# Vector-engine order in a delta-rule layer, and fewer stored copies for the attention that follows, in a two-layer decoder on one core

## The chip, the cores and the metric

The kernel runs on one core of a Trainium2 chip. The core has five engines with instruction streams of their own: PE (TensorE, matrix products into PSUM; PEld is its weight load), DVE (VectorE), ACT (ScalarE), POOL (GpSimd) and SP (SyncE, which here issues most transfers). Each engine takes its instructions strictly in order and waits on semaphores that other engines or transfers raise. Sixteen DMA engines move data between HBM and SBUF. The metric is the device time of one execution in microseconds (us); the time before is the median of 3 runs.

## The reference, cut to what matters

The program computes six layers on `x` of shape (4, 512, 512): a selective scan, a quantized linear layer, a mixture of experts, a gated delta rule (16 heads of 128), a cross-attention (32 heads of 16) and a ternary feed-forward layer. The change touches the delta rule and the cross-attention:

```python
def step(S, inp):                       # delta rule, one token; S is 128 x 128 for each head
    qt, kt, vt, gt, bt = inp
    S = S * jnp.exp(gt)[..., None]
    vd = (vt - jnp.einsum('bhkv,bhk->bhv', S, kt)) * bt[..., None]
    S = S + kt[..., None] * vd[:, :, None, :]
    return (S, jnp.einsum('bhkv,bhk->bhv', S, qt))
# q, k, v are causal 4-tap convolutions of x @ W with a SiLU; q and k are normalized to length one

q = apply_axial_rope((x @ Wq).reshape(b, n, 32, 16), pos_map)      # cross-attention
k = apply_axial_rope(k, ctx_pos_map)
logits = jnp.einsum('bqhd,bkhd->bhqk', q, k) * scale
w = jax.nn.softmax(logits, axis=-1)
attn = jnp.einsum('bhqk,bkhd->bqhd', w, v)
```

## The kernel before

The phases run one after the other, each in a block of its own; `PHASES` lists them.

**The delta rule (`delta_heads`).** The work is cut into 64 units, one for each batch and head, each with 512 tokens in 4 chunks of 128. A unit passes through four stages: `front` (projections, convolutions, the decay, the key's normalization, and seven "levels" of products within a chunk), `middle`, `late` (the inverse of a triangular matrix) and `back` (the state carried from chunk to chunk). `pipeline` writes them out in rounds: round i does `front` of unit i, `late` of unit i - 2 and `back` of unit i - 3. A round has 27 slots, and in each slot the stages are written in the order `back`, `late`, `middle`, `front`. Every engine gets its list by the same loop, so a constant such as `CONV_V_SLOTS` sets only where an engine's instruction stands among that engine's own. Nothing is reordered at run time. Rounds 3 to 63, 61 in all, hold both a `front` and a `back`.

`back` is one chain through three engines. For chunk c: PE multiplies the last state (L2225, from_state), DVE subtracts (L2095, rhs), PE multiplies by the inverse (L2233), ACT copies (L1946, vd), PE makes the new state's increment and the output (L2237, L2241, L2242, to_state), DVE updates the state (L2101 for chunk 0, L2103 for chunks 1 and 2). On PE the chain of chunk 3 stands ahead of the first level product of `front` (L2164), which also waits for the last tap of the convolution of v and for the normalized key. From L2164 on PE, DVE and POOL pass the levels to each other. The convolution of v is one ACT operation (L1910, the last tap with bias) and three DVE taps (L2000), each on 128x512 elements; `k_scale` comes from ACT (L1902), and the multiplication of the key by it is L2037.

**The cross-attention.** `project_qkv` makes the rotated q and k and splits each into 3 parts of type bf16 (`PARTS = 3`). The score product needs the sum over 8 pairs of parts, `PART_PAIRS`; 8 pairs of 16 dimensions fill the 128 rows of one matrix product. For each of the 4 batches POOL makes parts 1 and 2 (L2405, L2408), then issues the stores to `parts_dram` (L2413): one of 512 KB for q and for k of each of the 8 pairs. ACT may write part 0 for batches 2 and 3 only when the stores before have landed (L2436), and POOL waits for all of them at the end. `attend` then runs over 128 heads: SP loads `q_stack` and `k_stack` of a head (L2585), 128 rows of 1 KB each, into one of 4 buffers (`RING = 4`), as soon as the products that read the buffer last are done; PE, DVE and ACT compute the scores, the softmax and the weighted sum.

The lines that decide the places:

```python
CONV_V_SLOTS = (8, 8, 9)
RHS_SLOTS, STATE_SLOTS, KEY_SLOT = (0, 3, 6, 8), (2, 5, 7), 7
for at, pair in enumerate(PART_PAIRS):                      # POOL, for w in q, k
    pool.dma_start(g["parts_dram"][w, at, ...], parts[:, half, w, pair[w], :, :])
```

## Time and profile before

| | |
|---|---|
| median of 3 runs | 6177.26 us (6175.43 to 6183.02) |
| the profiled execution | 6183.02 us, its span 6181.4 us |
| busy: PE, DVE, ACT, POOL | 4972.5, 3916.5, 2733.2, 2091.4 us |
| delta rule | its first product (L2141) starts at 1757.4 us of the span, its last rhs (L2095) at 4899.4 us |
| attention | the first store of parts starts at 5037.2 us, the block of the 128 heads at 5214.0 us; its last score product (L2612) at 5837.9 us |

The profile is of one execution. "Busy" counts an engine's own instructions; the granted clock (PEclk) is that of PE as a share of full speed, where 1.00 stands for 2.4 GHz and 0.50 for 1.2 GHz. In a timeline each row has the start in us, the length in us, the engine, the line, the operation with output and inputs, and in brackets how long the engine had been idle and who released it. Transfers have rows of their own in the view of the DMA queues: a DMA is cut into packets, and besides the packets of data there is a small one from each DMA engine that took part.

### The profile page before, as it was taken

Reading aid. Unit: us, or ns where it says so; the run is one execution under the profiler, and the core shown is the slowest. Engines: PE = TensorE matmul, PEld = TensorE weight load, DVE = VectorE, ACT = ScalarE, POOL = GpSimd, SP = SyncE. Lnnn points to the kernel's source line nnn. Section 1 sums busy time; section 2 is a strip of 40 time slices with the busy share of each in tenths; the row PEclk is TensorE's granted clock in tenths of the full one; section 3 lists DMA queues with packets and bytes.
Section 4 is the critical chain, followed back from the end, with each engine's and each line's share of the span. In section 5 each row is a group of like instructions: output and inputs, shape, how many; then the busy total and the mean of one; then the engine's idle time right before and its main releaser. Section 6 shows DMA issues by size and latency. Waiting matters only on the chain. (4 is left out here: it accounts for less than half of the span.)

```text
span 6181.4 us, 82487 instructions
## 1 busy us (share of the span) xinstructions
PE 4972.5 (80%) x24879; PEld 3272.6 (53%) x24965; DVE 3916.5 (63%) x6588; ACT 2733.2 (44%) x4960; POOL 2091.4 (34%) x2663
## 2 busy tenths in 40 slices
PE   5788747999577888888888888888888665888856
PEld 3566534555245666666666666666666432444423
DVE  4677663222347777777777777777777344888756
ACT  5555351111124444544444444544454212777732
POOL 2455400110234544445444454454544144000100
PEclk8899878999779999999999999999999887999989
DMA  2011005344321111111111111111111034111110
GB/s 59 28 28 29 21 21 193 102 141 154 124 64 55 37 42 37 48 54 44 42 41 48 50 46 40 47 42 41 45 46 30 13 129 136 55 54 53 44 56 27
DMA packets 355561, 365.98 MB, mean 59 GB/s; under 512 B 100192, under 2 KB 253280, under 8 KB 353920
## 3 DMA queue, kind: packets, MB, share of 16 engines
q1 hardware_dynamic: 335472, 286.73, 15.7%
q0 software_dynamic: 19744, 74.99, 3.5%
q8 instruction: 176, 2.88, 0.2%
q14 instruction: 169, 1.38, 0.1%
HBM read 264.76 MB, written 96.86 MB: 59 GB/s over the span
## 5 line engine op out<-in xcount | busy, mean ns | idle before, releaser
L1811 POOL TENSOR_TENSOR delta_rule_suffix<-delta_rule_suffix,delta_rule_prefix 128x256 f32<-128x256 f32 x448 | 499.0, 1114 | 1192.4 <-ACT delta_rule_prefix L1905 767.6
L2152 PE MATMUL delta_rule_proj<-delta_rule_hT,delta_rule_w_qkv 128*128 128x512 f32 x1024 | 468.1, 600 | 0.0
L2176 PE MATMUL delta_rule_level<-delta_rule_qk_second,delta_rule_k_first 128*128 128x128 f32 x3072 | 426.0, 283 | 51.5 <-DVE delta_rule_L_small L1984 40.1
L2176 PEld LDWEIGHTS delta_rule_level<-delta_rule_qk_second,delta_rule_k_first 128*128 128x128 f32 x3072 | 386.1, 195 | 100.0 <-issue 77.9
L481 DVE TENSOR_TENSOR_SCAN scan_hs<-scan_decay,scan_inp 128x512 f32<-128x512 f32 x256 | 308.5, 1216 | 196.2 <-PE scan_inp L543 90.5
L315 POOL TENSOR_TENSOR scan_hc<-scan_hs,scan_c_rows 128x512 f32<-128x512 f32 x256 | 334.5, 1312 | 283.8 <-DVE scan_hs L481 267.8
L1802 POOL TENSOR_TENSOR delta_rule_k_first<-delta_rule_qk,delta_rule_suffix 128x256 f32<-128x256 f32 x384 | 304.7, 793 | 321.4 <-PE delta_rule_level L2164 289.7
L2053 DVE TENSOR_TENSOR delta_rule_prefix<-delta_rule_prefix 128x256 f32<-128x256 f32 x448 | 286.8, 640 | 134.0 <-PE delta_rule_level L2164 95.0
L1995 DVE TENSOR_TENSOR delta_rule_qk_second<-delta_rule_qk,delta_rule_prefix 128x512 f32<-128x512 f32 x448 | 339.6, 758 | 47.5 <-issue 12.1
L1939 ACT ACTIVATE delta_rule_R<-delta_rule_inv 128x512 f32<-128x512 f32 x192 | 114.7, 597 | 571.1 <-PE delta_rule_inv L2211 571.1
L2000 DVE SCALAR_TENSOR_TENSOR delta_rule_qk<-delta_rule_proj,delta_rule_conv_w,delta_rule_qk 128x511 f32<-128x511 f32 (+2 forms) x384 | 287.3, 748 | 109.2 <-ACT delta_rule_qk L1882 82.3
L2660 DVE TENSOR_REDUCE attend_top<-attend_scores 128x1 f32<-128x512 f32 x512 | 327.2, 680 | 42.6 <-DMA scan_c_rows<-bc_dram 42.6
L2694 ACT ACTIVATE attend_probs<-attend_scores,attend_top 128x512 f32<-128x512 f32 x512 | 346.0, 686 | 5.3 <-DVE attend_top L2660 5.3
L543 PEld LDWEIGHTS scan_inp<-scan_b_diag,scan_duT 128*128 128x128 f32 x2048 | 277.6, 199 | 112.6 <-issue 107.9
L553 PE MATMUL scan_y_ps<-scan_hc,main_ident 128*128 128x512 f32 x512 | 274.3, 618 | 66.7 <-POOL scan_hc L315 66.5
L2152 PEld LDWEIGHTS delta_rule_proj<-delta_rule_hT,delta_rule_w_qkv 128*128 128x128 f32 x1024 | 186.1, 191 | 229.6 <-issue 188.6
L2620 PEld LDWEIGHTS attend_turned<-main_ident,attend_probs 128*128 128x128 f32 x2048 | 229.5, 141 | 112.7 <-ACT attend_probsT L2707 93.9
L543 PE MATMUL scan_inp<-scan_b_diag,scan_duT 128*128 128x128 f32 x2048 | 282.2, 283 | 2.7 <-ACT scan_duT L395 2.7
L2612 PE MATMUL attend_scores<-attend_k_stack,attend_q_stack 128*128 128x512 bf16 x449 | 163.5, 389 | 147.7 <-ACT attend_probs L2694 98.3
L2620 PE MATMUL attend_turned<-main_ident,attend_probs 128*128 128x128 f32 x2048 | 275.0, 277 | 4.1 <-ACT attend_probs L2694 1.6
L2678 DVE COPY attend_probsT<-attend_turned 128x512 f32<-128x512 f32 x256 | 177.0, 691 | 122.5 <-PE attend_turned L2620 107.4
L2259 PE MATMUL delta_rule_seq<-delta_rule_w_o,delta_rule_o_kept 128*128 128x512 f32 x512 | 232.6, 597 | 10.7 <-DMA delta_rule_w_o<-in_kda_wo 5.6
(465 smaller groups left out, 11612.9 us busy)
## 6 DMA issues: line engine op xcount, KB each, us to landing
parts_dram<-qkv_parts POOLq DMA_DIRECT2D x64, 512.0 KB, 10.5
moe_w_d<-in_w_down SPq DMA_DIRECT2D x39, 512.0 KB, 4.3
scan_c_rows<-bc_dram SPq DMA_DIRECT2D x64, 256.0 KB, 3.5
delta_rule_w_qkv<-in_kda_wq SPq DMA_DIRECT2D x64, 256.0 KB
delta_rule_w_qkv<-in_kda_wk SPq DMA_DIRECT2D x64, 256.0 KB
delta_rule_w_qkv<-in_kda_wv SPq DMA_DIRECT2D x64, 256.0 KB
delta_rule_inv_beta<-beta_dram SPq DMA_DIRECT2D x64, 256.0 KB
delta_rule_w_o<-in_kda_wo SPq DMA_DIRECT2D x64, 256.0 KB, 4.9
```

The costliest lines, as they stand in the source:

```text
L315: pool.tensor_tensor(hc[:, u % RING, :], hs[:, u % RING, :], c_rows[:, n, :], ALU.mult).then_inc(weighed, 1)
L481: dve.tensor_tensor_scan(hs[:, u % RING, :], decay[:, u % RING, :], flat(inp_ps[u % INPUTS]), 0.0, ALU.mult, ALU.add).then_inc(scanned, 1)
L543: last = pe.matmul(inp_ps[u % INPUTS][:, c, :], duT[:, b % 2, c, k * P:(k + 1) * P], b_diag[:, n, c, :], start=True, stop=True)
L1802: pool.tensor_tensor(halves(k_first[:, i % 2, :], s, 0), halves(qk[p][:, 1, :], s, 0), first, ALU.mult).then_inc(k_ready, 1)
L1811: pool.tensor_tensor(first, first, whole_second, ALU.mult).then_inc(suffix_done, 1)
L1995: dve.tensor_tensor(qk_second[:, i % 2, :, :].rearrange("p j (n s) -> p j n s", s=s), qk[p][:].rearrange("p j (n two s) -> p j n two s", t ...
L2000: return dve.scalar_tensor_tensor(to[:, back_by:S], src[:, 0:S - back_by], conv_w[i][:, h, TAPS - 1 - back_by:TAPS - back_by], to[:, back_ ...
L2152: last = pe.matmul(to, w_qkv[p][:, i, k, :], hT[:, b % 2, k, :], start=(k == 0), stop=(k == DT - 1))
L2176: last = pe.matmul(level_ps[(i + 1) % 2][:, c, :], left, qk_second[:, i % 2, :, c * CHUNK // 2:(c + 1) * CHUNK // 2], start=True, stop=True)
L2620: last = pe.transpose(turned[i % 2][:, q, :], probs[:, j % 2, q, i * P:(i + 1) * P], g["ident"][:])
L2660: dve.tensor_reduce(top[:, j % 2, i:i + 1], scores[i][:], AX, ALU.max, negate=True).then_inc(max_done, 1)
L2694: act.activation(probs[:, j % 2, i, :], scores[i][:], ACT.Exp, bias=top[:, j % 2, i:i + 1], accum_out=head_sums[:, j % 2, i:i + 1]).then_i ...
```

## The change

It has two parts. In the delta rule, DVE's list within a round is changed: the multiplication of the key (slot 7) is written straight behind the decay's operations in slot 6, the first two taps of v go from slot 8 to slot 7, and the `back` steps follow the regular pattern of three slots for each chunk that PE's list has: the state of chunk 2 goes from slot 7 to slot 8, and rhs of chunk 3 from slot 8 to slot 9. In the cross-attention, each of the 3 parts is stored once instead of once for every pair it is in (`parts_dram` holds 3 instead of 8 images), and the stacks are put together when they are loaded: for each part a of q, one load repeats it for its 3 (or 2) pairs, and one loads parts 0 to 2 (or 0 and 1) of k.

```diff
-        V_PROJ_SLOT, V_OUT_SLOT, CONV_V_SLOTS = 3, 6, (8, 8, 9)
+        V_PROJ_SLOT, V_OUT_SLOT, CONV_V_SLOTS = 3, 6, (7, 7, 9)
-        RHS_SLOTS, STATE_SLOTS, KEY_SLOT = (0, 3, 6, 8), (2, 5, 7), 7
...
                         dve.scalar_tensor_tensor(lnu[:], z[:], 0.0, lnu[:], ALU.max, ALU.add).then_inc(softplus_done, 1)
-                    elif slot == KEY_SLOT:
                         dve.wait_ge(k_scale_done, n + 1)
...
-                    if slot in RHS_SLOTS[1:]:
-                        c = RHS_SLOTS.index(slot)
-                        dve.wait_ge(from_state, (CHUNKS - 1) * n + c)
...
-                    elif slot in STATE_SLOTS:
+                    if slot < 3 * CHUNKS:
+                        c, part = divmod(slot, 3)
+                        if part == 0 and c > 0:
+                            dve.wait_ge(from_state, (CHUNKS - 1) * n + c)
...
+                        elif part == 2 and c < CHUNKS - 1:
+                            dve.drain()
+                            dve.wait_ge(to_state, CHUNKS * n + c + 1)
...
                         for w in range(2):
-                            for at, pair in enumerate(PART_PAIRS):
-                                pool.dma_start(g["parts_dram"][w, at, bass.ds(2 * bb + half, 1)].rearrange("o c p s -> p (o c) s"),
-                                               parts[:, half, w, pair[w], :, :]).then_inc(parts_stored, 16)
+                            for part in range(PARTS):
+                                pool.dma_start(g["parts_dram"][w, part, bass.ds(2 * bb + half, 1)].rearrange("o c p s -> p (o c) s"),
+                                               parts[:, half, w, part, :, :]).then_inc(parts_stored, 16)
...
-                        for stack, source in ((q_stack, q_dram), (k_stack, k_dram)):
-                            sp.dma_start(stack[:, s, :], source[:, bass.ds(n, 1), at, :].rearrange(
+                        for a in range(PARTS):
+                            pairs = [pair for pair in PART_PAIRS if pair[0] == a]
+                            lo, count = PART_PAIRS.index(pairs[0]) * X_DIM, len(pairs)
+                            to = slice(lo, lo + count * X_DIM)
+                            sp.dma_start(q_stack[to, s, :], q_dram[a, bass.ds(n, 1), at, :].to_broadcast(
+                                [count, X_DIM, S])).then_inc(stack_loaded[s], 16)
+                            sp.dma_start(k_stack[to, s, :], k_dram[0:count, bass.ds(n, 1), at, :].rearrange(
                                 "e o d s -> (e o) d s")).then_inc(stack_loaded[s], 16)
```

DVE in the first round that has a `back` too, from the subtraction for chunk 2 on, before. `delta_rule_rhs` and `delta_rule_state` are of `back`, `lnu`, `qk` and `v` of `front`:

```order
L2095 TENSOR_TENSOR delta_rule_rhs<-delta_rule_v_rows,delta_rule_seq 128x128
L2030 SCALAR_TENSOR_TENSOR delta_rule_lnu<-delta_rule_u,delta_rule_lnu 128x512
L2032 TENSOR_TENSOR delta_rule_lnu<-delta_rule_lnu,delta_rule_e 128x512
L2034 SCALAR_TENSOR_TENSOR delta_rule_lnu<-delta_rule_z,delta_rule_lnu 128x512
L2103 SCALAR_TENSOR_TENSOR delta_rule_state<-delta_rule_state,delta_rule_decay_end,delta_rule_seq 128x128
L2037 TENSOR_TENSOR delta_rule_qk<-delta_rule_qk,delta_rule_k_square 128x512
L2095 TENSOR_TENSOR delta_rule_rhs<-delta_rule_v_rows,delta_rule_seq 128x128
L2000 SCALAR_TENSOR_TENSOR delta_rule_v<-delta_rule_level,delta_rule_conv_w,delta_rule_v 128x511
L2000 SCALAR_TENSOR_TENSOR delta_rule_v<-delta_rule_level,delta_rule_conv_w,delta_rule_v 128x510
L2000 SCALAR_TENSOR_TENSOR delta_rule_v<-delta_rule_level,delta_rule_conv_w,delta_rule_v 128x509
```

The same place in the changed kernel:

```order
L2094 TENSOR_TENSOR delta_rule_rhs<-delta_rule_v_rows,delta_rule_seq 128x128
L2029 SCALAR_TENSOR_TENSOR delta_rule_lnu<-delta_rule_u,delta_rule_lnu 128x512
L2031 TENSOR_TENSOR delta_rule_lnu<-delta_rule_lnu,delta_rule_e 128x512
L2033 SCALAR_TENSOR_TENSOR delta_rule_lnu<-delta_rule_z,delta_rule_lnu 128x512
L2035 TENSOR_TENSOR delta_rule_qk<-delta_rule_qk,delta_rule_k_square 128x512
L1999 SCALAR_TENSOR_TENSOR delta_rule_v<-delta_rule_level,delta_rule_conv_w,delta_rule_v 128x511
L1999 SCALAR_TENSOR_TENSOR delta_rule_v<-delta_rule_level,delta_rule_conv_w,delta_rule_v 128x510
L2101 SCALAR_TENSOR_TENSOR delta_rule_state<-delta_rule_state,delta_rule_decay_end,delta_rule_seq 128x128
L2094 TENSOR_TENSOR delta_rule_rhs<-delta_rule_v_rows,delta_rule_seq 128x128
L1999 SCALAR_TENSOR_TENSOR delta_rule_v<-delta_rule_level,delta_rule_conv_w,delta_rule_v 128x509
```

The state of chunk 2 stood ahead of the key and of all three taps of v; now the key and the first two taps stand ahead of it, and rhs of chunk 3 is behind it and ahead of the third tap. PE's list has the same order in both.

SP at the first head of the attention, before (ISA rows are register instructions):

```order
L2585 ISA
L2585 DMA attend_q_stack<-parts_dram 128x1x512
L2585 ISA
L2585 DMA attend_k_stack<-parts_dram 128x1x512
L2583 ISA
L2585 ISA
```

and in the changed kernel:

```order
L2586 ISA
L2586 DMA attend_q_stack<-parts_dram 48x1x512
L2588 ISA
L2588 DMA attend_k_stack<-parts_dram 48x1x512
L2586 ISA
L2586 DMA attend_q_stack<-parts_dram 48x1x512
L2588 DMA attend_k_stack<-parts_dram 48x1x512
L2586 ISA
L2586 DMA attend_q_stack<-parts_dram 32x1x512
L2588 DMA attend_k_stack<-parts_dram 32x1x512
```

Two loads of 128 rows for each head have become six, four of 48 rows and two of 32. POOL's stores go from 16 to 6 for each batch.

## Rows read from the trace of the kernel before

**Rows 1.** Stretches of the span: busy time, granted clock, DMA share, GB/s.

```profile
2200.00:4700.00 2500.00, 2197.48 (x11395) 1554.49 (x11395) 1848.80 (x3130) 1203.15 (x1926) 1170.49 (x1566) 0.96 0.16 44
...
5300.00:5800.00 500.00, 417.89 (x2818) 234.13 (x2866) 401.53 (x731) 396.77 (x1026) 19.20 (x100) 1.00 0.18 54
```

**Rows 2.** L2034, one for each unit: durations, first and last start.

```profile
L2034 DVE SCALAR_TENSOR_TENSOR delta_rule_lnu<-delta_rule_z,delta_rule_lnu x64: 691/692/693, 1776.6 to 4779.8; 128x512 f32<-128x512 f32 x64
```

**Rows 3.** Timeline of one round, DVE, ACT and PE.

```profile
3439.11 0.35 DVE L2103 SCALAR_TENSOR_TENSOR delta_rule_state<-delta_rule_state,delta_rule_decay_end,delta_rule_seq 128x128 f32<-128x128 f32 x1
...
3439.51 0.49 PE L2225 MATMUL delta_rule_seq<-delta_rule_state,delta_rule_qk_state 128*128 128x128 f32 x2 [0.86 <-DVE delta_rule_state L2103]
...
3439.64 0.69 DVE L2037 TENSOR_TENSOR delta_rule_qk<-delta_rule_qk,delta_rule_k_square 128x512 f32<-128x512 f32 x1 [0.18 <-ACT delta_rule_k_square L1902]
3440.13 0.76 ACT L1910 ACTIVATE delta_rule_v<-delta_rule_level,delta_rule_conv_b,delta_rule_conv_w 128x512 f32<-128x512 f32 x1
3440.25 0.28 DVE L2095 TENSOR_TENSOR delta_rule_rhs<-delta_rule_v_rows,delta_rule_seq 128x128 f32<-128x128 f32 x1
...
3440.59 0.49 PE L2233 MATMUL delta_rule_seq<-delta_rule_rhs,delta_rule_X 128*128 128x128 f32 x2 [0.59 <-DVE delta_rule_rhs L2095]
...
3440.92 2.39 DVE L2000 SCALAR_TENSOR_TENSOR delta_rule_v<-delta_rule_level,delta_rule_conv_w,delta_rule_v 128x511 f32<-128x511 f32 x3 [0.39 <-ACT delta_rule_v L1910]
3441.79 0.29 ACT L1946 ACTIVATE delta_rule_vd<-delta_rule_seq 128x128 f32<-128x128 f32 x1
...
3442.14 0.49 PE L2237 MATMUL delta_rule_seq<-delta_rule_vd,delta_rule_k_rows 128*128 128x128 f32 x2 [1.06 <-ACT delta_rule_vd L1946]
...
3442.69 0.54 PE L2242 MATMUL delta_rule_o<-delta_rule_QT,delta_rule_vd 128*128 128x128 f32 x2
...
3443.46 2.05 PE L2164 MATMUL delta_rule_level<-delta_rule_qk 128*128 128x128 f32 x8 [0.23 <-DVE delta_rule_v L2000]
```

**Rows 4.** L2164: what it waited for.

```profile
  DVE delta_rule_v L2000: 36.4, 60
```

**Rows 5.** PE's clock ahead of L2164 and from its start on.

```profile
3438.66:3443.46 4.80, 2.07 (x10) 1.42 (x11) 3.83 (x7) 3.61 (x10) 0.84 (x1) 0.93 0.84 243
3443.46:3446.20 2.74, 2.74 (x13) 2.74 (x14) 1.12 (x2) 0.40 (x1) 0.52 (x1) 0.50 0.05 20
```

**Rows 6.** POOL's timeline around the stores.

```profile
5037.16 12.06 POOL L2413 DMA_DIRECT2D parts_dram<-qkv_parts  x16 [0.77 <-POOL qkv_parts L2408]
...
5073.82 11.22 POOL L2413 DMA_DIRECT2D parts_dram<-qkv_parts  x15 [0.67 <-POOL qkv_parts L2408]
...
5180.85 1.15 POOL L2408 TENSOR_TENSOR qkv_parts<-qkv_rest,qkv_parts 128x512 bf16<-128x512 f32 x1
...
5214.01 0.95 POOL L2593 MEMSET attend_v_head<- 128x1024 f32 x1 [4.23 <-POOLq L2377]
```

**Rows 7.** ACT's timeline, the same stretch.

```profile
5104.55 1.08 ACT L2437 ACTIVATE qkv_parts<-qkv_turned 128x512 bf16<-128x512 f32 x2 [27.99 <-DMA parts_dram<-qkv_parts]
```

**Rows 8.** Waits of PE, 4985 to 5225 us: us in total, times, longest.

```profile
PE qkv_turned L2466 <- DVE qkv_rest L2497: 15.1, 4, 6.0
```

**Rows 9.** DMA queues, 5147 to 5175 us: packets, MB, share of 16 engines.

```profile
q0 software_dynamic: 2304, 8.39, 91.1%
```

**Rows 10.** SP's timeline in the attention.

```profile
5502.09 0.62 SPq L2585 DMA_DIRECT2D attend_q_stack<-parts_dram  x1
5502.90 0.62 SPq L2585 DMA_DIRECT2D attend_k_stack<-parts_dram  x1
5506.97 0.62 SPq L2585 DMA_DIRECT2D attend_q_stack<-parts_dram  x1
```

**Rows 11.** Packets of one head's two loads, 5503 to 5507.9 us.

```profile
DMA packets 272, 0.26 MB, mean 54 GB/s; under 512 B 16, under 2 KB 272, under 8 KB 272
```

**Rows 12.** Packets of one load of `qkv_ctx_tile`, 5117 to 5120 us.

```profile
DMA packets 272, 0.13 MB, mean 44 GB/s; under 512 B 16, under 2 KB 272, under 8 KB 272
```

**Rows 13.** DMA queues, 5300 to 5800 us.

```profile
q1 hardware_dynamic: 27865, 26.86, 17.8%
```

25 lines of the change are left out of this document (11 added, 14 removed).

## The prediction

> **What bounds the kernel now.** The order of reading was: the stretches of the span with their granted clock, the timeline of one round of the delta rule, what the first level product waits for, the timelines of POOL and ACT around the stores, then SP and the DMA queues in the attention.
>
> The delta rule takes about half the span. L2034 stands once in a unit, 64 times from 1776.6 to 4779.8 us [rows 2], so a round lasts 3003.2 / 63 = 47.7 us, with PE busy 88% of it [rows 1] and no engine full. What sets a round is not one engine but what is handed on. In the timeline [rows 3] the reader is to see two strands that meet at L2164, the first level product, from which the rest of the round is counted. One is the state chain of `back`: state of chunk 2 at 3439.11, L2225 at 3439.51, rhs at 3440.25, L2233 at 3440.59, the copy vd at 3441.79, L2237 at 3442.14, L2242 ending at 3443.23. The other is the convolution of v: ACT at 3440.13, three taps on DVE from 3440.92 to 3443.31. L2164 starts at 3443.46. The wait is put down to the taps, 60 times, 36.4 us in all [rows 4], but the chain stands right beside them, 0.08 us earlier: neither has slack.
>
> In the attention's first part the stores bound the ends. ACT waits 27.99 us until 5104.55 for the stores of two batches [rows 7]. The last parts are made at 5180.85 + 1.15 = 5182.0 and the next block begins at 5214.01 [rows 6]: 32 us of stores alone. Over the heads SP's loads are hidden: two issues 0.81 us apart, then nothing until the next head 4.88 us after the last one's [rows 10]; PE's clock there is 1.00 [rows 1].
>
> **Part one, DVE's order.** No instruction is added or removed, each keeps its length, so only places count. The key's multiplication waits for ACT's k_scale; it began at 3439.64, 0.18 us after DVE was free [rows 3], so to have it ahead of the state gives at most those tenths. Taps 1 and 2 of v can't start sooner either: at 3440.92 they followed ACT's L1910 (3440.13 + 0.76 = 3440.89) with DVE idle 0.39 us before. Both moves forward give nothing. Queued behind the two taps, which wait for ACT, is now the state of chunk 2, whose operands are ready by 3439.11. It starts when they end: 3440.92 + 2/3 of 2.39 = 3442.5, with the drain 3442.6, that is 3.5 us late. PE waits for it with everything behind it, L2164 too, as PE's list is unchanged.
>
> From there the chain runs free: state 0.35, L2225 0.49, rhs 0.28, L2233 0.49, vd 0.29, L2237 to the end of L2242 1.09, together 2.99; five handovers at 0.05 (state to L2225: 3439.46 to 3439.51) and 0.23 ahead of L2164 make 3.5 [rows 3]. L2164 starts at 3446.1 instead of 3443.46: 2.6 us late. Of the 3.5 us some 0.9 come back, as rhs no longer queues behind the key and vd no longer behind ACT's work on v. The third tap follows rhs and ends at about 3444.7, hidden.
>
> PE's clock is a second term. L2164 runs in a stretch at 0.50, the 1.2 GHz level, after 4.80 us in which PE was busy 2.07 us [rows 5]; 13 products filled its 2.74 us. The idle stretch becomes 2.6 us longer. If only the slow stretch shifts onto the chain, L2164 gets back what the chain loses; if both run slow, the chain's 2.07 us of PE work roughly double at most. I take 0.4 us. Ends for the whole: 2.0 us a round (the slow stretch passes before L2164, whose 2.05 us shrink) and 4.3 (2.6 and 1.7). I take 3.0, near the timeline's sum. There are 61 rounds with both stages: 61 x 3.0 = +183 us, ends +122 and +262. Nothing behind can give it back: all the levels are counted from L2164.
>
> **Part two, the stores.** 2304 packets of 8.39 MB, one batch's 16 stores, took 91.1% of 28 us [rows 9], 25.5 us, so 6 stores take 9.6 us; with 1.4 us to the first packet and 0.5 us to land, 11.5 us. POOL's issue falls from 12.06 us for 16 to 4.5 us for 6 [rows 6]. Batches 0 and 2 no longer block POOL; PE's 15.1 us of waits behind it [rows 8] are two rounds of 7.5 us, and of each I take 3.5 us as gained, since its last tile still needs its own chain (ends 0 and 7.5). ACT's release: stores issued from 5073.82 freed it at 5104.55, 30.7 us later; now 11.5 us, so 19.2 gained. At the end: 5182.66 was the first issue (0.66 after 5182.0) and 5213.4 the end, 30.7 us; now 11.5, 19.2 gained. Sum 19.2 + 19.2 + 7 = -45 us, ends -35 and -53.
>
> **Part three, the loads.** The bytes of a head are the same, but six DMAs replace two. SP: 6 x 0.81 = 4.86 us at the old length of an issue, against a head of 4.88 us: just covered, and shorter if 48 rows cost less than 128. The engines: a head's two loads give 272 packets, 16 of them small [rows 11], so 8 DMA engines for each load, whose source has 8 parts outermost; one load with 128 rows outermost has 16 small packets by itself [rows 12], so 16 engines. If the outermost dimension of the source sets the number, the new loads, with 3 or 2 outermost, go on 3 or 2 engines, 16 rows on each, and an engine that serves all six carries 96 rows in a head instead of 32. A packet takes 17.8% of 16 engines over 500 us by 27865 packets = 51 ns [rows 13]. 102 packets x 51 ns = 5.2 us; without the six small ones 4.9. I take 5.05, that is 0.17 us over the head's 4.88, x 128 = +22, and 4 us for the first head, which waits for six issues instead of two: +26 us. Ends: 0, when packets overlap better with fewer engines at work, and +290 (the same head's 272 packets lie in some 2.4 us, 34 to an engine, 70 ns each: 102 x 70 = 7.1 us, 2.27 x 128).
>
> The trace shows the number of engines for 8 and for 16 outermost, none for 3. The Trainium skill, "DMA: Bandwidth & Descriptors", section "Rules for kernel authors", says that an outermost dimension of c copies, a zero-stride broadcast above all, confines a DMA to at most c engines, which the count of 8 agrees with. By that rule this term is what is taken here; were the loads spread over 16 engines, it would be the 4 us of the first head alone.
>
> **The sum.** 183 - 45 + 26 = +164 us on the profiled execution's 6183.0: 6347. That execution was the slowest of three, 5.8 us over the median, so the predicted median is 6341 us.
>
> **The rivals.**
> (A) As summed: chance 0.60.
> (B) The attention becomes bound by the few DMA engines at the upper price, 7.1 us a head. For it: the 70 ns measured over a whole burst. Against: that burst holds its own start and end, which a steady queue doesn't have. 183 - 45 + 290 = +428: 6605 us. Chance 0.12.
> (C) The late state also keeps PE slow over the chain and the first levels, 4.3 us a round: 262 - 45 + 26 = +243, 6420 us. For it: the low clock follows the idle stretch today already. Chance 0.17.
> (D) Not slower: the lateness at L2164 is absorbed, because the levels that follow wait for something that isn't late. It decides from under (45 - 26) / 61 = 0.3 us a round. For it: PE's wait at L2164 is booked on the taps and not on the chain [rows 4]. Against: PE's list holds the chain ahead of L2164, and the chain ended 0.23 us before it. The time then is -19 to -45: about 6145 us. Chance 0.09.
> (E) The change does not do what it says: DVE's state does not wait, because the taps come in good time, say when ACT's operation on v is earlier by 2 us than in the round read, and a part of the 2.6 us remains: half, +79 - 45 + 26 = +60, 6237 us. Chance 0.02.
>
> **How the numbers follow.** The range is 6235 to 6500: A with its own ends (2.0 to 3.6 us a round, loads 0 to +100) fills 6250 to 6450, C and E lie in it, D and most of B, 0.19 to 0.21 together, are left out. A measurement of this kernel can tell about 0.2%, 12 us. Faster by more than that: D but for its edge, 0.08. Within it: 0.02. Slower: A, B, C and E, 0.90.
>
> **What would show it.** In the changed profile the state of chunk 2 starts behind the second tap and L2164 starts with no wait for the taps, but for the vd copy or PE's own chain; a round lasts 50 to 52 us; DVE waits for to_state no more there. If a round stays at 47.7 us, part one is wrong. ACT's wait for stores falls from 28 to under 10 us, and the next block starts some 12 us after the last parts. In the attention a head takes 4.9 to 5.3 us and PE waits for the stack's DMA in most heads, with 16 small packets a head (3 + 3 + 3 + 3 + 2 + 2; six loads on all engines would leave 96); 4.88 us and no such wait would show the loads hidden, 7 us would show B.

## The result, and the profile after

The changed kernel takes 6406 us (median of 4 executions, 6398 to 6416) against 6179 us of the kernel before (4 executions, 6175 to 6183): a ratio of 1.037, 95% interval 1.035 to 1.039, slower. Forecast were 6341 us with a range of 6235 to 6500. The sign was as forecast, and so was the mechanism of the order and of the stores. The third term, the loads, was three times too small, and another engine than the forecast one set it.

The profiled executions differ by more than the medians: a span of 6421.3 us against 6181.4. These 239.9 us divide by three marks: the first start of L2034 [rows 2], which is L2033 in the changed kernel, POOL's first store of the parts, and POOL's MEMSET, with which the attention's heads begin [rows 6].

| stretch | before | after | difference | forecast |
|---|---|---|---|---|
| up to the first L2034 | 1776.6 | 1777.0 | +0.4 | 0 |
| first L2034 to the first store (delta rule, first parts made) | 3260.6 | 3455.0 | +194.4 | +183 |
| first store to MEMSET (parts made and stored) | 176.9 | 134.4 | -42.5 | -45 |
| MEMSET to the end (heads, rest) | 967.4 | 1054.9 | +87.5 | +26 |

Of the 194.4 us, 190.4 lie between the first and the last start of L2034 (3193.6 against 3003.2).

**The delta rule.** First the instructions of the changed L2033 (min/median/max ns, first and last start), then the timeline of one round of the changed kernel: start, us, engine, line, what is written from what, and in brackets the idle time ahead of it.

```profile
L2033 DVE SCALAR_TENSOR_TENSOR delta_rule_lnu<-delta_rule_z,delta_rule_lnu x64: 691/693/693, 1777.0 to 4970.6; 128x512 f32<-128x512 f32 x64
```

```profile
3434.59 0.69 DVE L2033 SCALAR_TENSOR_TENSOR delta_rule_lnu<-delta_rule_z,delta_rule_lnu 128x512 f32<-128x512 f32 x1
...
3435.91 0.69 DVE L2035 TENSOR_TENSOR delta_rule_qk<-delta_rule_qk,delta_rule_k_square 128x512 f32<-128x512 f32 x1 [0.63 <-ACT delta_rule_k_square L1901]
...
3437.19 1.58 DVE L1999 SCALAR_TENSOR_TENSOR delta_rule_v<-delta_rule_level,delta_rule_conv_w,delta_rule_v 128x511 f32<-128x511 f32 x2 [0.59 <-ACT delta_rule_v L1909]
3438.85 0.35 DVE L2101 SCALAR_TENSOR_TENSOR delta_rule_state<-delta_rule_state,delta_rule_decay_end,delta_rule_seq 128x128 f32<-128x128 f32 x1
...
3439.25 0.49 PE L2223 MATMUL delta_rule_seq<-delta_rule_state,delta_rule_qk_state 128*128 128x128 f32 x2 [4.33 <-DVE delta_rule_state L2101]
3439.78 0.29 DVE L2094 TENSOR_TENSOR delta_rule_rhs<-delta_rule_v_rows,delta_rule_seq 128x128 f32<-128x128 f32 x1 [0.58 <-PE delta_rule_seq L2223]
...
3440.12 0.80 PE L2231 MATMUL delta_rule_seq<-delta_rule_rhs,delta_rule_X 128*128 128x128 f32 x2 [0.38 <-DVE delta_rule_rhs L2094]
...
3440.95 0.28 ACT L1945 ACTIVATE delta_rule_vd<-delta_rule_seq 128x128 f32<-128x128 f32 x1 [2.76 <-PE delta_rule_seq L2231]
...
3442.72 1.91 PE L2162 MATMUL delta_rule_level<-delta_rule_qk 128*128 128x128 f32 x8
```

L2034 in the round of [rows 3], in the kernel before:

```profile
3438.31 0.69 DVE L2034 SCALAR_TENSOR_TENSOR delta_rule_lnu<-delta_rule_z,delta_rule_lnu 128x512 f32<-128x512 f32 x1
```

Read against [rows 3], with the start of L2034 or L2033 as zero: the state of chunk 2 started 0.80 us later before and 4.26 us later now. DVE stood idle twice for ACT (0.63 and 0.59 us) with the state's operands ready, and then worked on two taps. PE waited 4.33 us for that state. L2162, which was L2164 [rows 3], no longer waits for the taps but stands directly behind the chain.

The clock around it, in the changed kernel: start and end of the stretch, its length, busy time with count of PE, PEld, DVE, ACT and POOL, granted clock, DMA share, GB/s.

```profile
3437.92:3442.72 4.80, 2.72 (x10) 2.24 (x11) 2.85 (x6) 0.55 (x3) 0.00 (x0) 0.68 0.00 0
3442.72:3445.46 2.74, 2.74 (x14) 2.74 (x14) 0.56 (x2) 0.60 (x1) 0.65 (x1) 0.50 0.00 0
...
3442.72:3446.47 3.75, 3.75 (x18) 3.75 (x18) 1.57 (x3) 0.60 (x1) 1.58 (x2) 0.50 0.00 0
3446.47:3449.27 2.80, 2.80 (x16) 1.77 (x15) 2.56 (x5) 0.60 (x1) 2.29 (x3) 1.00 0.00 0
```

and in the kernel before, behind the stretch of [rows 5]:

```profile
3446.20:3449.00 2.80, 2.80 (x15) 1.80 (x15) 2.66 (x3) 0.02 (x1) 2.52 (x3) 1.00 0.01 3
```

Ahead of the first level product the clock is now 0.68 where it was 0.93 [rows 5]. The products of the chain itself show it: L2231 has 0.80 us in place of 0.49 of the L2233 before. Behind that start it is 0.50 in both, for 2.74 us before and for 3.75 us now.

**The stores.** POOL's timeline (L2411 is L2413 of the kernel before), then ACT's wait for the stores between 5170 and 5372 us (us in total, times, longest), in the changed kernel.

```profile
5232.02 4.63 POOL L2411 DMA_DIRECT2D parts_dram<-qkv_parts  x6 [0.77 <-POOL qkv_parts L2406]
...
5350.46 1.15 POOL L2406 TENSOR_TENSOR qkv_parts<-qkv_rest,qkv_parts 128x512 bf16<-128x512 f32 x1
...
5366.41 0.95 POOL L2596 MEMSET attend_v_head<- 128x1024 f32 x1 [9.62 <-POOLq L2375]
```

```profile
ACT qkv_parts L2435 <- DMA parts_dram<-qkv_parts: 9.6, 1, 9.6
```

Six stores are issued in 4.63 us where sixteen took 12.06 [rows 6], and ACT waits 9.6 us where it waited 27.99 [rows 7].

**The loads.** SP's timeline over one head and the first issue of the next, in the changed kernel:

```profile
5704.67 0.74 SPq L2586 DMA_DIRECT2D attend_q_stack<-parts_dram  x1
5705.60 0.75 SPq L2588 DMA_DIRECT2D attend_k_stack<-parts_dram  x1
5706.55 0.73 SPq L2586 DMA_DIRECT2D attend_q_stack<-parts_dram  x1
5707.39 0.73 SPq L2588 DMA_DIRECT2D attend_k_stack<-parts_dram  x1
5708.31 0.67 SPq L2586 DMA_DIRECT2D attend_q_stack<-parts_dram  x1
5709.09 0.65 SPq L2588 DMA_DIRECT2D attend_k_stack<-parts_dram  x1
5710.03 0.74 SPq L2586 DMA_DIRECT2D attend_q_stack<-parts_dram  x1
```

and the third load of the first head, when next to nothing had been issued before it:

```profile
5369.46 0.73 SPq L2586 DMA_DIRECT2D attend_q_stack<-parts_dram  x1
```

The issues stand back to back: 5710.03 - 5704.67 = 5.36 us a head, where two issues of 0.62 us were followed by idle time until 4.88 us were over [rows 10]. The issue is as long with an almost empty queue (0.73 us) as in the middle of the heads, so it isn't loads piled up ahead of it that make it long. From 5400 to 6000 us SP waits for nothing, and PE waits for the loads in most heads:

```profile
PE attend_scores L2615 <- DMA attend_k_stack<-parts_dram: 101.5, 69, 2.9
```

### The profile page after: what moved, and what is told of

It reads as the page before. It is cut to its first block and busy times, and to the rows that moved or that the text cites. A ratio compares the mean times of both kernels' runs of the same rounds, so it can differ in the third digit from the quotient of the medians.

```text
span 6421.3 us, 83647 instructions
## 1 busy us (share of the span) xinstructions
PE 5027.0 (78%) x24879; PEld 3351.2 (52%) x24965; DVE 3933.4 (61%) x6588; ACT 2739.6 (43%) x4960; POOL 2059.8 (32%) x2623
## 5 line engine op out<-in xcount | busy, mean ns | idle before, releaser
L2223 PE MATMUL delta_rule_seq<-delta_rule_state,delta_rule_qk_state 128*128 128x128 f32 x384 | 92.0, 324 | 297.2 <-DVE delta_rule_state L2101 266.4
L2615 PE MATMUL attend_scores<-attend_k_stack,attend_q_stack 128*128 128x512 bf16 x449 | 135.0, 397 | 212.9 <-DMA attend_k_stack<-parts_dram 147.5
L2223 PEld LDWEIGHTS delta_rule_seq<-delta_rule_state,delta_rule_qk_state 128*128 128x128 f32 x384 | 65.7, 200 | 350.1 <-DVE delta_rule_state L2101 304.4
```

## The experiments

Each ratio is against the kernel before, run on the same chip beside it, with its 95% interval. The first four take the change apart by its parts.

**Part one alone.** VectorE's order as changed, stores and loads as before:

```diff
-        V_PROJ_SLOT, V_OUT_SLOT, CONV_V_SLOTS = 3, 6, (8, 8, 9)
+        V_PROJ_SLOT, V_OUT_SLOT, CONV_V_SLOTS = 3, 6, (7, 7, 9)
-        RHS_SLOTS, STATE_SLOTS, KEY_SLOT = (0, 3, 6, 8), (2, 5, 7), 7
+        RHS_SLOTS, STATE_SLOTS, KEY_SLOT = (0, 3, 6, 9), (2, 5, 8), 7
-                    elif slot == KEY_SLOT:
                         dve.wait_ge(k_scale_done, n + 1)
```

> The kernel before with part one alone: VectorE's new order in the delta rule (key multiplication and taps 1 and 2 of v ahead of the state of chunk 2), the stores and loads of the parts as they were. Theory (the order costs the wait of VectorE behind the taps, about 3 us in each of 61 rounds, and nothing else of the change is in it): the delta rule is 190 us longer as in the kernel after, the rest as before, 6179 + 190 = 6369, from 6355 to 6380. Rival (the order is harmless, and the longer rounds come from a lower clock that something else in the changed kernel brings): about 6179. The attention's stretch of loads should be 604 us long, as before.

Measured: 6378 us, ratio 1.032 (1.030 to 1.034), +195 us. The last L2034 starts at 4970.8, as in the changed kernel. The order alone makes the delta rule's loss.

**Parts two and three alone.**

```diff
-                            for at, pair in enumerate(PART_PAIRS):
+                            for part in range(PARTS):
...
+                        for a in range(PARTS):
...
+                            sp.dma_start(q_stack[to, s, :], q_dram[a, bass.ds(n, 1), at, :].to_broadcast(
+                                [count, X_DIM, S])).then_inc(stack_loaded[s], 16)
+                            sp.dma_start(k_stack[to, s, :], k_dram[0:count, bass.ds(n, 1), at, :].rearrange(
+                                "e o d s -> (e o) d s")).then_inc(stack_loaded[s], 16)
```

> The kernel before with parts two and three alone: each part is stored once, and a head of the attention takes six loads with blocks of 16 rows outermost, VectorE's order as it was. Theory (the gain of the stores, 38 us, and the loss of the loads, 87 us, are each independent of the order): 6179 - 38 + 87 = 6228, from 6215 to 6240, and a head takes 5.4 us. Rival (in the changed kernel the loads were slowed by what the longer delta rule left behind, or by the clock): the prediction's own number for the two parts, 6179 - 45 + 26 = 6160.

Measured: 6213 us, ratio 1.0043 (1.0027 to 1.0060), +30 us; 15 us less than I expected and just under my range. The loads take 5.44 us a head as in the changed kernel. Some 4 of the 15 us are the stores, whose gain I had put at 38: here the MEMSET starts at 5172.2 where it started at 5214.0. Most of the rest is a stall that only the changed kernel's profile has in that size; it is told below.

**Six loads, rows in another order.** As the run before, with the 16 rows of a part outermost:

```diff
-                            sp.dma_start(q_stack[to, s, :], q_dram[a, bass.ds(n, 1), at, :].to_broadcast(
-                                [count, X_DIM, S])).then_inc(stack_loaded[s], 16)
+                            sp.dma_start(q_stack[to, s, :], q_dram[a, bass.ds(n, 1), at, :].rearrange("o d s -> d o s").to_broadcast(
+                                [X_DIM, count, S])).then_inc(stack_loaded[s], 16)
...
-                                "e o d s -> (e o) d s")).then_inc(stack_loaded[s], 16)
+                                "e o d s -> d (e o) s")).then_inc(stack_loaded[s], 16)
```

> As the run with stores once and six loads, but each load's rows are ordered with the 16 rows of a part outermost and the parts within (the same order for q and k, so that the scores are the same): each load then spreads over 16 DMA engines where it used 3 or 2. Three theories. If SyncE's issuing is the bound and its length follows the number of loads alone (0.73 us each), nothing changes: 5.4 us a head and 6228. If issuing is shorter for a load with more rows outermost (0.616 us at 8 in the kernel before, 0.32 us at 128), six take 3.7 us or less, the head falls back to TensorE's 4.88 us and the time to 6179 - 38 + 3 = about 6144. If the few DMA engines were the bound, which SyncE's issue rows speak against, also about 6144, but then SyncE's issue would still take 0.73 us in the trace with gaps between, which six of them in 4.88 us allow: 4.4 us.

Measured: 6143 us, ratio 0.9937 (0.9921 to 0.9954), as the second theory had it. SP's timeline, and what SP waited for from 5400 to 5700 us, in this kernel:

```profile
5501.17 0.57 SPq L2588 DMA_DIRECT2D attend_q_stack<-parts_dram  x1
5501.92 0.57 SPq L2590 DMA_DIRECT2D attend_k_stack<-parts_dram  x1
```

```profile
SPq L2588 <- PE attend_scores L2617: 25.7, 54, 0.5
```

An issue takes 0.57 us in place of 0.65 to 0.75, and SP again waits for PE, which sets the pace. From 5400 to 5700 us this kernel has 5911 packets under 512 bytes, that is 5911 / (300 / 4.88) = 96 for each head, six loads on 16 engines; the changed kernel has 881 in the same stretch, 881 / (300 / 5.44) = 16. So both the issue and the number of engines moved, and this run alone doesn't tell them apart.

**The issues on two queues.** The rows as in the changed kernel, on 3 and 2 engines, but q's loads issued by POOL, those of four heads ahead of the same four heads' copies of v (with semaphores of their own, for which PE waits too):

```diff
-                            sp.dma_start(q_stack[to, s, :], q_dram[a, bass.ds(n, 1), at, :].to_broadcast(
-                                [count, X_DIM, S])).then_inc(stack_loaded[s], 16)
...
+                                    pool.dma_start(q_stack[lo:lo + count * X_DIM, s, :], q_dram[a, bass.ds(n, 1), rows, :].to_broadcast(
+                                        [count, X_DIM, S])).then_inc(q_loaded[s], 16)
```

> As the run with stores once and six loads of 48 or 32 rows on 3 or 2 DMA engines (VectorE's order as before), but the three loads of q are issued by GpSimd and only the three of k by SyncE. If SyncE's issuing is the bound (six times 0.73 us and register work of 0.15 us between), SyncE now needs some 2.7 us a head, the head falls back to TensorE's 4.9 us, and the time to 6179 - 38 + 3 = about 6144. If the DMA engines that carry a head's packets were the bound, splitting the queues changes nothing: 5.4 us a head and 6213, as measured with one queue. Between them: my own count of 102 packets of 51 ns on the busiest engine would allow 5.05 to 5.2 us a head, 6155 to 6165.

Measured: 6139 us, ratio 0.9925 (0.9909 to 0.9942). SP issues k's loads in the same shape and at the same 0.74 and 0.68 us, though it issues half as many, and waits for PE:

```profile
SPq L2589 <- PE attend_scores L2627: 135.8, 62, 2.3
```

That settles k's half: three loads of a head in the old row order, at the old length of an issue, cost nothing once another engine issues the other three. For q it is not as clean, since POOL's queue may spread a transfer differently: the trace has 13247 packets under 512 bytes from 5400 to 5700 us, not 881. What stays is that SP's 5.36 us of issuing go and with them the loss.

**The key's multiplication alone.** It joins the softplus in slot 6, ahead of the state of chunk 2:

```diff
-                    elif slot == KEY_SLOT:
                         dve.wait_ge(k_scale_done, n + 1)
```

> The kernel before with the smallest piece of part one alone: the key multiplication moves from the slot behind the state of chunk 2 to one ahead of it. Theory (all instructions of VectorE put ahead of that state delay it by their duration and wait, 0.67 and 0.63 us): the state 1.3 us later and the chain behind it, 0.5 to 1.3 us a round, so 6179 + 30 to 80. Rival (the key multiplication runs in time in which VectorE waited anyhow, and only the taps cost): 6179 within 6.

Measured: 6222 us, ratio 1.0062 (1.0046 to 1.0079), +39 us, 0.64 us in each of 61 rounds. The key gains nothing by its place (it starts 1.33 us after L2034, as before), since it waits for ScalarE; but now that wait stands ahead of the state.

**The taps' slots alone.**

```diff
-        V_PROJ_SLOT, V_OUT_SLOT, CONV_V_SLOTS = 3, 6, (8, 8, 9)
+        V_PROJ_SLOT, V_OUT_SLOT, CONV_V_SLOTS = 3, 6, (7, 7, 9)
```

> The kernel before with one piece of part one: taps 1 and 2 of v stand behind the key multiplication and ahead of the right side of chunk 3; the state of chunk 2 stays ahead of all of them. Theory (what stands behind the taps on VectorE waits for ScalarE's first tap of v and 1.6 us of taps): the right side of chunk 3 is 2.2 us late and the first level's matmuls 1.4 to 2.0 us, in 61 rounds 6179 + 85 to 120. Rival (only the state of chunk 2 behind the taps costs, as the chain from the right side has slack): 6179 + 0 to 30.

Measured: 6283 us, ratio 1.0158 (1.0141 to 1.0175), +101 us. In this kernel's timeline the right side stands behind the taps:

```profile
3437.22 1.57 DVE L2000 SCALAR_TENSOR_TENSOR delta_rule_v<-delta_rule_level,delta_rule_conv_w,delta_rule_v 128x511 f32<-128x511 f32 x2 [0.58 <-ACT delta_rule_v L1910]
3438.71 0.28 DVE L2095 TENSOR_TENSOR delta_rule_rhs<-delta_rule_v_rows,delta_rule_seq 128x128 f32<-128x128 f32 x1
```

**The slots of state and right side alone.**

```diff
-        RHS_SLOTS, STATE_SLOTS, KEY_SLOT = (0, 3, 6, 8), (2, 5, 7), 7
+        RHS_SLOTS, STATE_SLOTS, KEY_SLOT = (0, 3, 6, 9), (2, 5, 8), 7
```

> The kernel before with the other piece of part one: the state of chunk 2 stands one slot later (behind the key multiplication, ahead of the taps), the right side of chunk 3 one slot later (behind taps 1 and 2). Theory: the key's 0.64 us, which cost 39 us alone, is hidden here since the right side waits for the taps anyhow, so the same as with the taps' piece alone, 6179 + 85 to 120, and the two pieces together cost more than either since only together do they put the state behind the taps. Rival (delays add up link by link): the key's piece and the taps' piece summed, 6179 + 125 to 160.

Measured: 6275 us, ratio 1.0146 (1.0129 to 1.0163), +94 us, the same as with the taps' piece. The state is 1.3 us late here, but the right side waits for the taps anyhow: delays on one engine don't add up, the latest counts.

**The order turned the other way.** On the kernel of 6143 us. V_SLOT sets ScalarE's copies of v's rows, which now stand behind the copy of vd of chunk 3; the block of V_OUT_SLOT, ScalarE's first tap of v, becomes the first of its `front`, ahead of the exponentials of slot 6:

```diff
-        SILU_V_SLOT, V_SLOT = 3, 7
+        SILU_V_SLOT, V_SLOT = 3, 10
-        V_PROJ_SLOT, V_OUT_SLOT, CONV_V_SLOTS = 3, 6, (8, 8, 9)
+        V_PROJ_SLOT, V_OUT_SLOT, CONV_V_SLOTS = 3, 6, (7, 8, 9)
-        RHS_SLOTS, STATE_SLOTS, KEY_SLOT = (0, 3, 6, 8), (2, 5, 7), 7
+        RHS_SLOTS, STATE_SLOTS, KEY_SLOT = (0, 3, 6, 8), (2, 5, 7), 8
...
+                    if slot == V_OUT_SLOT:
+                        act.wait_ge(v_projected, n + 1)
```

> Stores once and six loads with the 16 rows of a part outermost (6143 as measured), and the order turned the other way: ScalarE issues the first tap of v ahead of the exponentials of the key's norm, and the copies of v's rows behind the copy of vd of chunk 3; VectorE takes state, tap 1, right side of chunk 3, key multiplication, tap 2, tap 3. Theory (VectorE and this chain set the start of the first level's matmuls in each round): VectorE is no longer idle between state and taps, tap 3 ends 0.5 us earlier, and the time is 6143 - 61 x 0.5 = about 6112, from 6095 to 6125. Rival (the round is set elsewhere, so that what starts earlier waits later): 6143 within 8.

Measured: 6044 us (6035 to 6063), ratio 0.9785 (0.9764 to 0.9806): 99 us under its base, three times the 31 us that I expected. The first level product starts 0.5 us sooner, as forecast. The rest lies behind that start, where the clock is another. PE's rows of this kernel from the first level on, the two stretches of the same round that answer to [rows 5], and those of the next round:

```profile
3339.49 1.13 PE L2164 MATMUL delta_rule_level<-delta_rule_qk 128*128 128x128 f32 x8 [0.64 <-DVE delta_rule_v L2000]
3340.46 1.06 PE L2176 MATMUL delta_rule_level<-delta_rule_qk_second,delta_rule_qk 128*128 128x128 f32 x8
```

```profile
3334.84:3339.64 4.80, 2.92 (x20) 2.21 (x19) 4.29 (x9) 4.54 (x10) 0.84 (x1) 1.00 0.28 53
3339.64:3342.38 2.74, 2.74 (x19) 2.26 (x20) 2.05 (x3) 0.07 (x1) 1.50 (x2) 1.00 0.64 191
...
3380.82:3385.62 4.80, 3.56 (x19) 3.18 (x17) 4.36 (x8) 3.81 (x9) 0.85 (x1) 0.70 0.81 256
3385.62:3388.36 2.74, 2.74 (x19) 2.42 (x19) 1.58 (x3) 0.76 (x2) 1.18 (x2) 0.91 0.06 24
```

L2164 takes 1.13 us for its 8 records, against 2.05 before [rows 3], and the clock is 1.00 against 0.50 [rows 5]. PE had been busy 2.92 of the 4.80 us ahead of it, against 2.07. The two kinds of rounds alternate: in every second one the clock falls over the chain already (0.70) and is nearly back when the first level begins (0.91). In none of rounds 10 to 59 does the first level run at 0.50 throughout, as it does in all of them in the kernel before.

**Its two pieces.** First the rows' copies alone:

```diff
-        SILU_V_SLOT, V_SLOT = 3, 7
+        SILU_V_SLOT, V_SLOT = 3, 10
```

> Stores once and six loads with 16 rows outermost (6143 as measured), and one piece of the order that brought 6044: ScalarE's copies of v's rows stand behind the copy of vd of chunk 3. Theory (the time is set by when taps and chain together let the first level's matmuls start): the chain from the right side of chunk 3 ends 0.7 us earlier, but VectorE's tap 3 still ends where it did, so the first level starts as before and the clock falls as before: 6143 within 8. Rival (of the 99 us most came from ScalarE no longer holding the copy of vd): 6143 - 50 to 90.

Measured: 6130 us, ratio 0.9918 (0.9901 to 0.9934), 13 us under its base and a little outside what I expected. L2164 starts where it did, in a typical round. The clock falls sooner here, over the chain already, and is still at 0.50 when the first level begins:

```profile
3426.43:3431.23 4.80, 3.56 (x14) 3.16 (x15) 3.92 (x7) 3.52 (x9) 0.84 (x1) 0.57 0.92 247
3431.23:3433.97 2.74, 2.74 (x14) 2.74 (x14) 1.12 (x2) 0.71 (x2) 0.52 (x1) 0.50 0.08 31
```

Then all but that, with ScalarE's first tap of v ahead of the exponentials:

```diff
-        V_PROJ_SLOT, V_OUT_SLOT, CONV_V_SLOTS = 3, 6, (8, 8, 9)
+        V_PROJ_SLOT, V_OUT_SLOT, CONV_V_SLOTS = 3, 6, (7, 8, 9)
-        RHS_SLOTS, STATE_SLOTS, KEY_SLOT = (0, 3, 6, 8), (2, 5, 7), 7
+        RHS_SLOTS, STATE_SLOTS, KEY_SLOT = (0, 3, 6, 8), (2, 5, 7), 8
```

> The same base with the other piece alone: ScalarE's first tap of v ahead of the exponentials, VectorE in the order state, tap 1, right side, key, taps 2 and 3, with the copies of v's rows where they were, ahead of the copy of vd. Theory (max of two paths): VectorE's tap 3 ends 0.65 us earlier, but the chain ends where it did, some 0.3 us earlier than the taps did before, so the first level gains 0.1 to 0.3 us and the clock still falls: 6143 - 5 to 25. Rival (the taps alone were late): all of the 99 us, 6044 to 6060.

Measured: 6107 us, ratio 0.9880 (0.9863 to 0.9896), 36 us under its base, more than I expected. L2164 starts 0.54 us sooner, but in most rounds at or near 0.50: its records still have a median of 421 ns. The pieces sum to 49 us and together they bring 99. Most of the missing 50 us lie behind the first level's start: from there to the end of the levels (table below) it takes 26.6 us with the rows' copies alone and 26.8 with the first tap alone, but 25.5 with both, and the clock over that stretch is what they change together.

**The key on GpSimd.** On the kernel of 6044 us:

```diff
+                    elif slot == KEY_SLOT:
+                        pool.wait_ge(k_scale_done, n + 1)
+                        pool.tensor_tensor(qk[p][:, 1, :], qk[p][:, 1, :], k_scale[:], ALU.mult).then_inc(k_normed, 1)
```

> The kernel that ran at 6044 with one more edit: GpSimd does the key multiplication (idle there from the end of its solve, 3 us earlier), so that VectorE's taps 2 and 3 end 0.69 us earlier. Theory (VectorE is without idle time from its softplus to tap 3, and what leaves it there shortens the round): GpSimd takes 1.3 us for it and ends before tap 3, the first level starts 0.6 us earlier, 6044 - 61 x 0.6 = about 6007. Rival (GpSimd's multiplication slows VectorE's taps beside it, or is itself late): 6044 or more.

Measured: median 6082 us, scattered from 6040 to 6096, ratio 0.9817 (0.9779 to 0.9855): the rival, at least in most executions; the fastest ties with the base. The profile is of the slowest one. Its timeline and two stretches, the second from the first level's start:

```profile
3458.74 1.27 POOL L1795 TENSOR_TENSOR delta_rule_qk<-delta_rule_qk,delta_rule_k_square 128x512 f32<-128x512 f32 x1 [4.54 <-ACT delta_rule_k_square L1910]
```

```profile
3456.99:3461.79 4.80, 3.56 (x16) 3.22 (x15) 3.89 (x7) 3.52 (x8) 2.12 (x2) 0.60 0.95 295
3461.79:3464.53 2.74, 2.74 (x14) 2.74 (x14) 0.56 (x2) 0.76 (x2) 0.66 (x1) 0.50 0.51 131
```

GpSimd took the 1.27 us that I expected and VectorE's last tap ended 3.98 us behind the start of the softplus's last step instead of 4.35. But the clock was at 0.60 already over the chain, so the chain became the later strand, and the first level started 5.09 us behind L2034 where it had been 4.64. What let the clock fall sooner here isn't settled; no engine's work had grown but GpSimd's, and what the execution of 6040 us looked like isn't known.

**The clock by itself.** If the clock is worth that much, it must show without any change of order. On the kernel of 6143 us, with VectorE's and ScalarE's order as before:

```diff
+                    if slot in (8, 9, 10):
+                        if slot == 8:
+                            pe.wait_ge(bank_read[0], 3 * (n + 1))
+                        for c in range((3, 2, 4)[slot - 8]):
+                            pe.matmul(proj_ps[0][:, c, :], g["ones"][:], g["ones"][:], start=True, stop=True)
```

> The kernel with stores once and six loads with 16 rows outermost (6143 as measured, VectorE's order as before), with nine more matmuls of 128 columns in each round whose result nobody reads, 3, 2 and 4 of them in the gaps of 0.86, 0.59 and 1.06 us in which TensorE waits for the chain ahead of the first level; each takes 0.22 us. Theory (part of what a late first level costs is the clock that falls to 0.50 as it starts, since TensorE had waited): the clock stays up, the first level and what follows run in the times of the kernel at 6044, and a round is 1.0 to 1.6 us shorter, 6143 - 60 to 95. Rival (the clock at that place costs nothing, the round is set by VectorE and the chain): 6143 or, as the extra matmuls delay the chain by 0.1 to 0.3 us, up to 6160.

Measured: 6070 us, ratio 0.9820 (0.9804 to 0.9837), 73 us under its base, within what the theory gave. The stretches that answer to [rows 5], and the records of the first level product (min/median/max ns) in this kernel:

```profile
3403.16:3407.96 4.80, 3.92 (x28) 3.18 (x28) 3.83 (x7) 3.77 (x10) 0.85 (x1) 1.00 0.70 243
3407.96:3410.70 2.74, 2.74 (x19) 2.26 (x20) 2.04 (x3) 0.25 (x1) 1.36 (x2) 1.00 0.06 22
```

```profile
L2169 PE MATMUL delta_rule_level<-delta_rule_qk x512: 275/275/554, 1782.0 to 4713.2; 128*128 128x128 f32 x171
```

The first level product starts 5.15 us behind L2034, as before (5.14), and nine matmuls that nobody reads make the round shorter. The same product (L2164) had a median of 421 ns in the kernel before. VectorE's and ScalarE's busy time in the 4.80 us ahead of it is what it was [rows 5], within 0.2 us.

All rounds side by side. The round is (last - first start of L2034) / 63; the next two columns are medians over rounds 10 to 59 of the time from that start to the first level product and to the copy of `decay_end` at the levels' end; the clock is the granted one from 2200 to 4600 us.

| kernel | us | round | to first level | to end of levels | clock |
|---|---|---|---|---|---|
| before | 6179 | 47.67 | 5.14 | 31.72 | 0.96 |
| key alone | 6222 | 48.26 | 5.79 | 32.07 | 0.95 |
| taps' slots alone | 6283 | 49.11 | 6.88 | 33.42 | 0.95 |
| state's slots alone | 6275 | 49.10 | 6.94 | 33.44 | 0.95 |
| part one | 6378 | 50.68 | 8.13 | 35.13 | 0.93 |
| the change | 6406 | 50.69 | 8.13 | 35.12 | 0.93 |
| order turned | 6044 | 46.02 | 4.64 | 30.12 | 0.98 |
| rows' copies alone | 6130 | 47.43 | 5.14 | 31.70 | 0.94 |
| first tap alone | 6107 | 46.97 | 4.60 | 31.41 | 0.97 |
| key on GpSimd | 6082 | 47.08 | 5.09 | 31.68 | 0.93 |
| nine matmuls | 6070 | 46.51 | 5.15 | 30.42 | 1.00 |

From the first level to the end of the levels there are 26.6 us in the kernel before, 27.0 with the change, 25.5 and 25.3 in the two kernels where the clock stays up. So the slow clock behind the first level's start cost 1.3 us a round already before, and the change leaves that and adds 0.4. Both go with the length of the stretch at 0.50: 2.74 us of it in the kernel before, 3.75 with the change, none with the nine matmuls, that is (26.6 - 25.3) / 2.74 and (27.0 - 25.3) / 3.75, some 0.46 us lost for each us at 0.50. The mean clock in the last column doesn't tell the price: with the rows' copies alone it is lower than in the kernel before (0.94 against 0.96) and the round isn't longer; the added time at 0.50 lies ahead of the first level there, which starts no later for it.

## Why the prediction came out as it did

**Part one, +183 forecast, +194 measured, +195 alone.** The mechanism is the one forecast. The state behind the two taps was forecast 3.5 us late and is 3.46 (4.26 - 0.80). The first level product was forecast 2.6 us late and is 3.0 (8.13 - 5.14): the chain's own products run at a clock of 0.68, which the prediction had put into its second term. That second term, 0.4 us, is met by the levels as well (27.0 - 26.6), where the stretch at 0.50 is 1.0 us longer. Together a typical round is 3.4 us longer, not 3.0. The mean over all of them is 194.4 / 61 = 3.2, since not every round has the full price; that brings the sum nearer to the forecast than its terms are. Rival C, 4.3 us a round, fell, and B, 7.1 us a head, with the 5.44 us below. So did D: the trace names the taps as L2162's releaser in 3 rounds where it named them in 60 [rows 4], and the kernel with part one alone is 195 us slower. That moving the key forward gives nothing was right but half told: alone it costs 39 us, as it takes its wait for ScalarE ahead of the state. In the full change this is hidden under the taps' wait.

**Part two, -45 forecast, -42.5 measured.** ACT's release came 18.4 us sooner (27.99 to 9.6; forecast 19.2). The stretch from the last part made to the MEMSET fell from 32.0 us (5182.0 to 5214.01 [rows 6]) to 14.8 (5351.6 to 5366.41), 17.2 us less (forecast 19.2). That leaves 6.9 us for POOL's freed issues, which is the 7 forecast; it is what remains of the difference, not read from a wait.

**Part three, +26 forecast, +87 measured: this is the step that failed.** The count of engines was right: 16 small packets a head was the sign named, and it is there. By the Trainium skill, "DMA: Bandwidth & Descriptors", section "Rules for kernel authors", an outermost dimension of c confines a DMA to at most c engines, and the two packet counts, 16 and 96 a head, agree with it. But the engines were not what bound. The term that was mis-sized is SP's issue: the prediction took 0.81 us from one issue to the next, six times that as 4.86 us and "just covered", and supposed that fewer rows would make it shorter. In fact 48 rows on 3 engines take 0.73 to 0.75 us of issue where 128 rows on 8 took 0.616, and with the register work between them six take 5.36 us. From the first head's first issue to the last head's it is (6057.87 - 5367.37) / 127 = 5.44 us a head, with the steps of each turn of the loop, which is outside the 4.9 to 5.3 that the prediction named. (5.44 - 4.88) x 128 = 72 us, where 22 were forecast. The two candidates were placed the wrong way round (5.05 for the engines, 4.86 for SP), and the 0.02 us by which SP was "just covered" were no margin. By the score products the 87 us divide so: the first starts 9.4 us behind the MEMSET where it was 5.9, which is 3.5 (forecast 4), and from the first to the last there are 701.9 us where there were 618.0, which is 84. Of these 84, 9.6 are a stall told in the last section, which hangs on how two instructions happened to fall; 74 are left. With 194.4 - 42.5 + 3.5 + 74.3 = 230 the terms come within 3 us of the 227 between the medians.

The range held the result all the same, and that was luck in part: its room for loads of up to +100 us had been made for the price of a packet on few engines, and its upper end for C, not for SP's issue; the +61 of part three fell into it. The prediction's "PE waits for the stack's DMA in most heads" came true, and would have come true under SP's bound as well; the rows that part the two are SP's own, back to back with no wait, and those were not named as a sign.

**What the better kernel adds.** The prediction's picture of two strands that meet at the first level, neither with slack, was right, and so an order that makes both shorter gains: 6044 us with the stores once, the loads on 16 engines and the order turned, 2.2% under the kernel before.

## What to carry to other kernels

Look first for an instruction that waits for another engine and stands ahead of one whose operands are ready and whose reader is on the chain, even if it is written there to be "early"; here the two taps and the key gained nothing and cost 195 us. When one transfer becomes several smaller ones, count the issuing engine first, by a row of the same shape, and treat a cover within a few per cent as no cover. Where PE works at 0.50 behind a wait, measure that wait's clock price by filling it with idle products: here it was 73 us, more than the 49 us that the two pieces of the better order brought one by one.

## What the runs showed of the hardware that I had not expected

**An issue is not cheaper for fewer rows.** Median lengths of one issue on SP: 0.616 us for 128 rows with 8 outermost, 0.73 to 0.75 for 48 rows with 3, 0.65 to 0.67 for 32 rows with 2, 0.57 for 48 or 32 rows with 16 outermost. Shape and order count, bytes don't. By the Trainium skill, "DMA: Bandwidth & Descriptors", section "Why a DMA increments its semaphore by 16 and not by 1", when SP issues a DMA that uses fewer than 16 engines, the issuing sequencer itself writes the part of the semaphore that the absent ones would have raised; that the issues on 16 engines are the shortest goes with it, but no run here isolates that write.

**The clock was worth more than the order.** It fell to 0.50 as the first level began, after 2.07 busy us in 4.80 in the kernel before, and was 1.00 after 3.92 with nine idle products. In the better order it was 1.00 after 2.92 in every second round, and in the others it fell over the chain and was back at 0.91. Busy time alone doesn't tell it: with the key on GpSimd and with the rows' copies alone PE shows 3.56 busy us there, longer because they ran at 0.60 and 0.57, and the first level ran at 0.50. The two pieces of the better order gave 13 and 36 us apart, and 99 together. Why one order keeps the clock up behind the first level's start and another doesn't stays open; what it costs is shown.

**A tiny copy held up by a run of additions on the other engine.** In the changed kernel's profile, near the end of the heads:

```profile
6059.69 13.96 DVE L2683 COPY xattn_sums<-attend_head_sums 128x4 f32<-128x4 f32 x1
```

```profile
6057.68 15.95 POOL L2606 TENSOR_TENSOR main_x_rows<-main_x_rows,attend_bout 128x512 f32<-128x512 f32 x13
```

VectorE's copy of 4 columns, 0.16 us elsewhere, takes 13.96 us and ends at 6073.65, with GpSimd's last addition (6073.63). In the kernel before the same copy (L2680) starts at 5841.87, takes 4.37 us and again ends with the last of 16 additions (5846.21). With the nine matmuls none of these copies takes over 0.7 us. So it depends on how the two happen to fall, and 13.96 - 4.37 = 9.6 of the 87 us of part three go with it. The Trainium skill, "SBUF — State Buffer", section "SBUF: two separate sides", says that VectorE, in its modes that use two ports, and GpSimd share a port pair that one of them holds for a whole instruction. The ends of the copies agree with it; here the loser waited out not one but some eleven additions in a row (13.96 us, at 15.95 / 13 = 1.23 us each).
